# New positions for the side stages between the steps of a selective scan, and weights loaded one at a time

**Profiler page.** The page is one execution under the profiler, slowest core; times in us unless marked ns, Lnnn a source line. Parts: engine busy times, 40 slices in busy tenths (PEclk is TensorE's granted clock), DMA queues, the critical chain, the costliest instruction groups (busy, mean ns, idle before and its releaser), DMA issues.

```text
span 369.6 us, 4004 instructions; the slowest of 8 cores (356.8 to 369.6 us)
## 1 busy us (share of the span) xinstructions
PE 277.9 (75%) x1238; PEld 192.8 (52%) x1238; DVE 305.1 (83%) x469; ACT 204.3 (55%) x360; POOL 221.8 (60%) x192
## 2 busy tenths in 40 slices
PE   3936889399674558988998968754698389999774
PEld 3623345235343446765955634332476256897564
DVE  2662786959989689999789999999995998999534
ACT  1592644929989744259565345579443556534131
POOL 3328253727668779683669756669797974552411
PEclk9896996679985666999999999975579659999899
DMA  6249931100013421000310301120702111000100
GB/s 142 81 80 300 254 77 32 29 18 30 28 31 121 126 84 38 1 3 0 88 54 4 85 28 30 28 75 20 109 21 95 43 43 30 28 2 0 57 2 28
DMA packets 16005, 21.69 MB, mean 59 GB/s; under 512 B 2728, under 2 KB 10576, under 8 KB 15728
## 3 DMA queue, kind: packets, MB, share of 16 engines
q1 hardware_dynamic: 15984, 21.44, 21.9%
HBM read 20.29 MB, written 1.15 MB: 58 GB/s over the span
## 4 chain that ended last, share of the span: by engine, by line
DVE 35%; PE 27%; issue 15%; ACT 14%; DMA 4%; POOL 2%; SPq 1%; DVEq 0%; POOLq 0%; ACTq 0%
DVE hrows L880 19%; DVE y L893 10%; PE hT L573 4%; PE pre_ps L591 3%; PE moe_ps L860 3%; PE moe_ps L839 2%; PE side_ps L724 2%; PE pre_ps L596 2%; DMA win_s<-in_win 2%; ACT hid L1341 2%; DMA bconv_s<-in_bconv 2%; PE side_ps L699 2%; DVE pre_ps L932 2%; PE moe_ps L829 1%; POOL bu L1359 1%
## 5 line engine op out<-in xcount | busy, mean ns | idle before, releaser
L1359 POOL TENSOR_TENSOR bu<-xs,bbc 128x1024 f32<-128x1024 f32 (+2 forms) x66 | 151.0, 2292 | 67.7 <-DVE hrows L880 40.7
L1116 ACT ACTIVATE dA<-dt,nega 128x256 f32<-128x256 f32 (+1 forms) x180 | 93.3, 545 | 86.7 <-DVE hrows L880 86.5
L880 DVE TENSOR_TENSOR_SCAN hrows<-dA,carry,bu 128x256 f32<-128x256 f32 (+1 forms) x124 | 121.2, 995 | 3.6 <-POOL bu L1359 2.8
L573 PE MATMUL hT<-ident,hrows 128*128 128x128 f32 x512 | 91.6, 318 | 41.0 <-DVE y L893 22.6
L573 PEld LDWEIGHTS hT<-ident,hrows 128*128 128x128 f32 x512 | 68.7, 162 | 74.4 <-DVE hrows L880 33.9
L893 DVE SCALAR_TENSOR_TENSOR y<-hT,cT,y 128x512 f32<-128x512 f32 x128 | 93.2, 729 | 8.6 <-PE hT L573 8.5
L880 DVE TENSOR_TENSOR_SCAN hrows<-dA,bu 128x256 f32<-128x256 f32 x56 | 35.9, 674 | 6.7 <-ACT dA L1116 6.6
L839 PE MATMUL moe_ps<-xnT,m_s 128*128 128x512 f32 x64 | 34.4, 664 | 3.5 <-ACT hid L1329 3.0
L860 PE MATMUL moe_ps<-m_s,hid 128*128 128x256 f32 x128 | 30.1, 379 | 0.0
L1514 POOL TENSOR_TENSOR hid<-hid,grow 128x512 f32<-128x512 f32 x16 | 21.8, 1374 | 6.5 <-DMA grow<-g_rows 6.5
L860 PEld LDWEIGHTS moe_ps<-m_s,hid 128*128 128x128 f32 x128 | 23.9, 190 | 3.4 <-issue 0.5
(11 more groups left out here) (202 smaller groups left out, 390.1 us busy)
## 6 DMA issues: line engine op xcount, KB each, us to landing
bbc<-b_rows SPq DMA_DIRECT2D x32, 128.0 KB, 3.3
bbc<-b_rows SPq DMA_DIRECT2D x16, 256.0 KB, 3.3
grow<-g_rows SPq DMA_DIRECT2D x16, 256.0 KB, 3.3
m_s<-in_m SPq DMA_DIRECT2D x2, 1024.0 KB, 12.1
win_s<-in_win SPq DMA_DIRECT2D x2, 512.0 KB, 6.3
f_s<-in_f SPq DMA_DIRECT2D x2, 512.0 KB, 14.4
xres<-in_x SPq DMA_DIRECT2D x1, 1024.0 KB, 16.2
out_y<-h SPq DMA_DIRECT2D x3, 256.0 KB, 2.2
```

The lines of the kernel that those rows point to most:

```text
L573: t = pe.transpose(hT[i % NHT][:, g * P:(g + 1) * P], hrows[:, (q * G + g) % (GROUPS * G), at:at + P], ident[:, :])
L880: dve.tensor_tensor_scan(hrows[:, s % (GROUPS * G), 0:W[k]], dA_tile(s), bu_tile(i)[:, r, :], carry[:, n, g:g + 1] if k else 0.0, ALU.mult ...
L1116: act.activation(dA_tile(s), dt[:, g, held(k)], ACT.Exp, scale=nega[:, g, n:n + 1]).then_inc(s_dA, 1)
L1359: pool.tensor_tensor(bu_tile(i), xs[:, blk, held(k)], bbc[q % NBB][:, 0:W[k]].unsqueeze(1).to_broadcast([P, n, W[k]]), ALU.mult).then_inc( ...
```

**Starting point.**

| quantity | value |
|---|---|
| median time | 370.7 us |
| the profiled execution | 371.71 us |
| its span, slowest core | 369.6 us |
| spans of the 8 cores | 356.8 to 369.6 us |
| granted TensorE clock of the cores, share of full | 0.889 to 0.860 |
| VectorE (DVE) busy | 305.1 us, 83% |
| TensorE (PE) busy | 277.9 us, 75% |
| GpSimd (POOL) busy | 221.8 us, 60% |
| ScalarE (ACT) busy | 204.3 us, 55% |
| DVE busy in 20 to 40 us | 9.59 us |
| DVE busy in 60 to 80 us | 15.20 us |
| DVE busy in 200 to 230 us | 29.72 us |
| DVE busy in 350 to 370 us | 7.15 us |

**Computes.**

```python
xn = layernorm(x)                                   # x: 8 x 1024 x 256
# mamba branch
xs, z = split(xn @ in_proj_w.T)                     # 512 + 512 columns
xs = silu(causal_conv4(xs) + conv_b)
dt_r, Bm, Cm = split(xs @ x_proj_w.T)               # 16 + 16 + 16
dt = softplus(dt_r @ dt_proj_w.T + dt_proj_b)
h_t = exp(dt * A) * h_{t-1} + dt * Bm * xs          # 512 channels x 16 states, over 1024 tokens
y = (sum_n h * Cm + D * xs) * silu(z)
h = ln(y @ out_proj_w.T + xn)
attn = ln(leaky(h @ ffn_w1.T + b1) @ ffn_w2 + b2 + h)
# expert branch, dense over 8 experts, gates of the top 2
logits = cos(xn, centroids) + xn @ w_route.T
gates = softmax(top2(logits))
ffn = sum_e gates[e] * (gelu(xn @ w1[e] + b1[e]) @ w2[e] + b2[e])
return x + attn + ffn
```

**Change tried.** Two things change. In SyncE's `fill` the gate half of the input projection (win_s, 512 KB) and the first expert weights (m1, 1 MB) are issued ahead of the wait for the B rows, and not behind it; the second expert weights (m2, 1 MB) move to `rest`, whose loads are no longer issued together at slot 1 but one at a time, each at a slot of its own. And nearly every number in the table SLOT is another one. Cut to the loads and to the entries that bear on the first 60 us:

```diff
-    "pe_turn_x": ((-3.99, -3.99), (54,)),
-    "pe_in": ((-5.97, -5.96, 6, 6.02), (58, 62)),
-    "pe_z": ((-6, 6.01, 6.03, 10, 89.01, 90.01, 92, 94),),
-    "pe_cent": ((10.01,),),
-    "pe_route": ((10.02,), (99,)),
+    "pe_turn_x": ((2.99, -9.48), (46.05,)),
+    "pe_in": ((-2.97, -7, 6, 6.01), (59.03, 63)),
+    "pe_z": ((-3.98, 6.01, 7.05, 11.06, 89.07, 90.1, 92.58, 94.07),),
+    "pe_cent": ((11.96,),),
+    "pe_route": ((-7.45,), (99.01,)),
...
-    "act_turn_x": ((-1, -1), (48.01,)),
-    "act_in": ((2, 3, 4.01, 6.01), (57, 63)),
-    "act_begin": ((-6,),),
-    "act_silu": ((16,), (80,)),
+    "act_turn_x": ((-5.96, -6.51), (48.47,)),
+    "act_in": ((-0.48, 1.02, 4.53, 6.05), (61.52, 63.04)),
+    "act_begin": ((-24.98,),),
+    "act_silu": ((14.45,), (79.96,)),
...
-    "dve_cent": ((-2, 9),),
-    "dve_logit": ((10,), (99,)),
+    "dve_cent": ((-4, 9.53),),
+    "dve_logit": ((11.56,), (100.54,)),
...
-    "pool_inv": ((-1,), (75,)),
+    "pool_inv": ((-7.91,), (81.53,)),
...
+    "sp_rest": ((15, 11, 3, 6.01, 17.05, 11.55, 13.05, 12.54, 20.54, 23.54),),
...
-        N_WIN, N_WFIRST, N_WREST, N_WMOE = 3 * 16, 7 * 16, 8 * 16, 2 * 16
+        N_WIN, N_WFIRST, N_WREST, N_WMOE = 3 * 16, 7 * 16, 9 * 16, 16
...
                 for k in range(1, NP):
                     load_x(k)
+                eng.dma_start(win_s[:, :, DI:], win[:, :, DI:]).then_inc(s_wz, 16)
+                eng.dma_start(m1_s[:, :, :, :], m1).then_inc(s_wmoe, 16)
                 w.wait_ge(s_brows, 1)
                 eng.dma_start(b_dram[:, tokens(0)], brows[DTR:DTR + DS, 0:W[0]]).then_inc(s_bdram, 16)
-                for q in range(2):
+                for q in range(NBB):
                     spread_b(q)
-                eng.dma_start(win_s[:, :, DI:], win[:, :, DI:]).then_inc(s_wz, 16)
-                eng.dma_start(m1_s[:, :, :, :], m1).then_inc(s_wmoe, 16)
-                eng.dma_start(m2_s[:, :, :], m2).then_inc(s_wmoe, 16)

             def rest():
-                yield 1
-                for dst, src in ((mb2_s[:, :], mb2), (wout_s[:, :, :], wout), (fb2_s[:, :], fb2), (f1_s[:, :, :], f1),
-                                 (fb1_s[:, :], fb1), (f2_s[:, :, :], f2), (ln1_col[:, :, :], ln1_rows), (ln2_s[:, :], ln2)):
+                at = row("sp_rest", 0)
+                for (dst, src) in ((mb2_s[:, :], mb2), (wout_s[:, :, :], wout), (fb2_s[:, :], fb2), (f1_s[:, :, :], f1),
+                                   (fb1_s[:, :], fb1), (f2_s[:, :, :], f2), (ln1_col[:, :, :], ln1_rows),
+                                   (ln2_s[:, :], ln2), (m2_s[:, :, :], m2)):
+                    yield next(at)
                     eng.dma_start(dst, src).then_inc(s_wrest, 16)
+                yield next(at)
                 eng.dma_start(xres[:, :, :], x_t).then_inc(s_xres, 16)
```

More of the change, by code:

```diff
@@ L44 @@
-    "pe_f2": ((85.01, 87.01), (170.01, 175, 178.01, 182)),
-    "pe_cent": ((10.01,),),
-    "pe_route": ((10.02,), (99,)),
-    "pe_m1": ((10.03, 14, 26.01, 28, 34.01, 38.01, 42.01, 46.01), (100, 102, 103, 105, 107, 109, 111, 112)),
-    "pe_gate": ((48,), (114,)),
-    "pe_m2": ((73, 74, 75.01, 79, 83.01, 89.01, 95, 97), (158, 164, 170, 178, 186, 186.01, 186.02, 190)),
-    "act_turn_x": ((-1, -1), (48.01,)),
-    "act_in": ((2, 3, 4.01, 6.01), (57, 63)),
-    "act_begin": ((-6,),),
-    "act_silu": ((16,), (80,)),
@@ L55 @@
[L55 to L69, removed]
-    "dve_cent": ((-2, 9),),
-    "dve_logit": ((10,), (99,)),
-    "dve_tap": ((3, 3.01, 4.02, 4.03, 4.04, 4.05, 6, 6.01, 6.02, 8, 8.01, 8.02), (61, 62.01, 62.01, 62.01, 62.01, 62.01, 65, 71.01, 71.02, 71.03, 71.04, 71.05)),
-    "dve_soft": ((42, 45), (88,)),
-    "dve_cT": ((49,), (91,)),
@@ L76 @@
[L76 to L88, removed]
@@ L89 @@
-    "pool_aff": ((94,), (222.01, 231.01)),
-    "pool_res": ((93,), (215.03, 223.03)),
-    "pool_inv": ((-1,), (75,)),
[L92 to L100, removed]
@@ L101 @@
-    "sp_out": ((96,), (192, 200.01)),
+    "pe_turn_x": ((2.99, -9.48), (46.05,)),
+    "pe_in": ((-2.97, -7, 6, 6.01), (59.03, 63)),
+    "pe_x": ((19.5, 20.01, 16.02, 25.98), (81.51, 81, 78.52, 77.51)),
+    "pe_dt": ((27, 30.49, 34, 36), (83.44, 85.95)),
+    "pe_skip": ((40.5, 46.01, 47.04, 51.01), (88.99, 89.48)),
+    "pe_turn_c": ((33.04,), (91.5,)),
+    "pe_z": ((-3.98, 6.01, 7.05, 11.06, 89.07, 90.1, 92.58, 94.07),),
+    "pe_turn_y": ((67, 68.01), (131.51, 132.51, 136.98, 139.5)),
+    "pe_out": ((71.03,), (134.48, 131.49)),
@@ new lines @@
+    "pe_turn_h": ((76.53,), (150, 153)),
+    "pe_f1": ((78.5, 80.01), (155, 156.5, 162.53, 167.5)),
+    "pe_f2": ((84.99, 87.99), (170.03, 174.49, 178.49, 182.98)),
+    "pe_cent": ((11.96,),),
+    "pe_route": ((-7.45,), (99.01,)),
+    "pe_m1": ((2.03, 14, 26.01, 28, 34.01, 38.01, 42.51, 46.51), (100, 102, 104.03, 106.01, 108.01, 110.01, 112.98, 114.01)),
+    "pe_gate": ((47.5,), (115.98,)),
+    "pe_m2": ((73, 74.02, 75.01, 79.02, 83.03, 89.53, 95.54, 97.54), (150, 160, 169.98, 177, 186.5, 185.03, 176.02, 190)),
@@ new lines @@
+    "act_turn_x": ((-5.96, -6.51), (48.47,)),
+    "act_in": ((-0.48, 1.02, 4.53, 6.05), (61.52, 63.04)),
+    "act_begin": ((-24.98,),),
+    "act_silu": ((14.45,), (79.96,)),
+    "act_skip": ((13, 18.5, 19.5, 21.52), (78, 73, 76.45, 80.94)),
+    "act_keep": ((21.55,), (76.59,)),
+    "act_dt": ((24.5, 30, 34, 38.5), (84.03, 87.53)),
+    "act_soft": ((37.01, 40.01), (63.51,)),
+    "act_yin": ((40.01, 41, 44.01, 47), (72.04, 82.05)),
+    "act_z": ((4.01, 6, 8, 11.49, 87.99, 89.5, 92.52, 101.53),),
@@ new lines @@
+    "act_yT": ((68.52, 64), (132, 123.5, 125.5, 127.54)),
+    "act_norm1": ((75.57,), (146.97, 143.96)),
+    "act_h": ((68.52,), (128.97, 150.02)),
+    "act_f1": ((78.99, 84.03), (153.52, 159.06, 161.53, 166.04)),
+    "act_norm2": ((96.01,), (196.49, 209.99)),
+    "act_gex": ((33.51,), (100.99,)),
+    "act_m1": ((14.03, 17.07, 23, 29, 36.99, 39.51, 40.52, 43.49), (100, 103.02, 103.01, 105.01, 107.01, 110.01, 111.99, 114.01)),
+    "act_gate": ((46.02,), (80.48,)),
+    "act_gelu": ((48.01,), (120.5,)),
@@ new lines @@
+    "dve_cent": ((-4, 9.53),),
+    "dve_logit": ((11.56,), (100.54,)),
+    "dve_tap": ((3, 3.01, 4.01, 4.02, 4.03, 4.03, 5.99, 6, 6.01, 7.99, 8.49, 8.5), (61.01, 62.02, 62.02, 62.02, 62.02, 62.02, 65.01, 72.02, 69.03, 69.04, 69.05, 69.02)),
+    "dve_soft": ((40, 44.02), (89.03,)),
+    "dve_cT": ((50.54,), (93.51,)),
+    "dve_res1": ((73.02,), (135.49, 141.01)),
+    "dve_stat1": ((55.5, 74.49), (114.98, 133.53, 143.04)),
+    "dve_res2": ((88.05,), (175.5, 183.51)),
+    "dve_stat2": ((88.01, 90.51), (170, 166.01, 175.56)),
@@ new lines @@
+    "dve_top": ((23.58,), (102.01,)),
+    "dve_sum": ((37.52,), (106.52,)),
+    "dve_fin": ((80.01, 98.49), (181, 191.47)),
+    "pool_pad": ((-18.47,), (16.58,)),
+    "pool_u": ((44.04, 39.54), (113.98,)),
+    "pool_yz": ((66.99, 64), (132.49, 130.97, 126.01, 122.04)),
+    "pool_rs1": ((73.99,), (147.52,)),
+    "pool_rs2": ((88.97,), (217.47,)),
+    "pool_aff": ((97.52,), (201.55, 213.52)),
+    "pool_res": ((90.45,), (230.55, 245.58)),
+    "pool_inv": ((-7.91,), (81.53,)),
+    "pool_logit": ((23.02,), (101.56,)),
@@ new lines @@
+    "pool_top": ((-6.99,), (76.97,)),
+    "pool_mask": ((32.49,), (100.01,)),
+    "pool_gate": ((44.97,), (114,)),
+    "pool_mg": ((52.53, 56, 60.01, 59.54, 62.02, 62.51, 67.02, 68.52), (122, 119.5, 116.01, 134.51, 139.53, 129.03, 115.52, 134.49)),
+    "sp_rest": ((15, 11, 3, 6.01, 17.05, 11.55, 13.05, 12.54, 20.54, 23.54),),
+    "sp_b": ((30.01,), (79.97,)),
+    "sp_gate": ((59.49,), (123.41,)),
+    "sp_grow": ((60, 56.01, 61.05, 63.04, 64, 67.03, 64.03, 65), (109.02, 116.48, 121.49, 122.97, 126.96, 142.47, 145.48, 147.49)),
@@ L102 @@
+    "sp_out": ((97.53,), (188.52, 220.5)),
 }
@@ L494, in main @@
             def main(slot):
-                if slot >= 0 and slot % G == 0 and slot // G + 2 < NQ:
-                    spread_b(slot // G + 2)
+                if slot > 0 and slot % G == 0 and slot // G + NBB - 1 < NQ:
+                    spread_b(slot // G + NBB - 1)
             def load_x(k):
```

**After the run.** The kernel now needs 2.9% less time.

The kernel after takes 361.88 us (median of four runs, 361.17 to 363.74), beside 371.25 us of the kernel before on the same chip. The ratio is 0.9711 with a 95% interval of 0.9657 to 0.9764: 2.9% faster (2.5% by the two medians).

What follows compares the result with a forecast made beforehand. The first 60 us were taken as bound by a chain through weight loads and TensorE, not VectorE. The sum: 370.7 - 7 (first tap) - 2 (logit slot) + 1 (shifted waits) = 362.7 us, range 355.5 to 369.0.

Steps and rivals of the forecast that it cites:

- The early weight load: Start of the kernel: gate half issued ahead of the B bounce moves the first convolution tap from 38.83 to about 32 us: 7 us.
- No new wait at the first scans: Four scans before the first tap: they move earlier too, centroid norm asked of GpSimd before the products; no new wait expected.
- A later slot for the gate logits: VectorE in the first 60 us: the later logit slot saves about half of two waits of 2.35 us, some 2 us.
- Faster broadcasts of B: Remaining weights spread over slots 3 to 24 free the queue for B; GpSimd waits 26.8 us, VectorE hardly sees it: nothing counted.
- Everything behind carries the same work: Rest of the kernel behind the changed start: same work as before, with only 1 us taken off the gain.
- The 1 us for shifted waits: Behind the start: 1 us taken off the gain for waits that shift there.
- Clock: Whole kernel: cores differ by 12.8 us with granted clock (0.860 to 0.889); a denser start could move it either way.
- The slower rival: Start: 1.5 MB ahead of the B bounce still occupies queues at 20 us; first scan 5 us late, about 375 us; slower 0.10.

**Why the time was close although several steps failed.**

The prediction of 362.7 us (range 355.5 to 369.0) lies 0.8 us from the 361.88 us measured. That it lies so near is luck in part: several terms of its sum were off, and in both directions. The sum was built on the load order, with everything behind it unchanged; that is not where most of the gain came from. The main cause is the new positions together with the early loads, in three stretches of the first 36 of the 192 scan steps. Rebuilt on the kernel before, the new loads with five positions at the start brought the scan of step 36 forward by 5.1 us, the spread projection of x by 2.8 us more, and three gate positions, which leave GpSimd idle beside four scans, by 3.2 us more: 11.1 us, where the whole change gives 11.3 us. (These are starts of steps in one profiled execution of each kernel; the kernel with all three parts took 364.38 us, median of four.)

**The early weight load: 7 us in the forecast, 1.7 us alone; the first step that failed.** The forecast had TensorE stand 7.65 us for the gate half of the input projection, compute a first tile of it and only then go on to the second piece, whose first convolution tap VectorE waited for. The chain was read rightly, though 7.65 us is the load's share of it; TensorE itself stood 6.98 us. In the kernel after it stands no more, the first gate tile starts at 22.46 us (forecast near 23) and the first convolution tap at 32.74 us (forecast about 32). The mistake was to take this end for the load's own work. With the loads alone the gate tile started at 22.64 us, but the tap only at 36.16 us in place of 38.83, scans gained 1.7 us, and the kernel took 369.79 us (ratio 0.9942, 0.9884 to 1.0001). When one wait is taken away the next in line ends last: here ScalarE's copy of the projection, issued behind a dA (the scan's first input, which ScalarE makes), and then GpSimd's copy of the convolution's margin, which ran at 34.45 us behind a product. With five positions added, the tap came at 32.09 us and step 12 came 5.5 us earlier. Yet the load is needed too: with the new positions and the old loads ScalarE, which now has the second piece's turn ahead of its dA, stood 8.27 us, the first scans began 6.6 us late, and that kernel took 365.82 us.

The Trainium skill, "PSUM — Partial Sum Buffer", section "Engine vs sequencer instructions", says that the queues of ScalarE, VectorE and GpSimd are strictly first in, first out. The trace agrees: a margin copy of 0.20 us started at 34.45 us, at the end of a product of 2.35 us ahead of it (32.17 us).

**No new wait at the first scans: not held, and small.** With the margin copy and the norms now in front of GpSimd's first products, the first scans wait 2.34 and 0.60 us for these products (bu, the scan's second input). The centroid norm's own wait fell from 4.48 to 0.46 us, so the two together still win 1.1 us.

**A later slot for the gate logits saves half of two waits of 2.35 us, some 2 us: too much.** The wait for the logits fell from 2.35 to 0.58 us, and the scans gained 2.3 us between steps 6 and 12 (3.3 to 5.6 us ahead of before). But the second wait is one for rows that TensorE turns, and it grew from 2.35 to 3.08 us: 4.70 us became 3.66 on the slowest core, and by the medians of the eight cores 1.46 and 1.73 us became 0.23 and 3.06. At step 16 the lead was down to 4.9 us.

**Faster broadcasts of B count for nothing: right early, not shown late.** GpSimd's waits for them fell from 26.8 to 10.5 us, while VectorE's waits for GpSimd's products stayed near 3 us in either kernel. But one broadcast of 9.24 us stands on the chain of waits at 245 us.

**"Everything behind carries the same work": the second step that failed.** The instructions are the same 469 on VectorE, but they cost 295.7 in place of 305.1 us. The eight scans of 256 columns that read both operands from SBUF took 1421 ns on average while GpSimd's products lay across them, and 670 ns once none did: 6.1 us less. Four longer scans and the softplus products give 2.7 us more. The step also took the stretch from 62 us on for full, where the page showed VectorE busy in 15.20 of the 20 us from 60 to 80 us: a block of eight matmuls of the projection of x on TensorE (5.62 us) and a wait of 4.25 us for dA lay at its end.

The Trainium skill, "SBUF — State Buffer", section "SBUF: two separate sides", says that a VectorE instruction with two SBUF inputs and a GpSimd one that reads SBUF take a shared pair of ports as an exclusive lock, and that the second to start waits until the first is done. The traces agree: of 252 such scans of 256 columns that began while a product ran, 251 ended 0.54 to 0.56 us after it, the 452 others lasted 656 to 690 ns, and scans with one operand in PSUM were spared (674 and 675 ns on average in the two kernels).

Not every microsecond of shorter scans counts. Putting the three gate positions back cost 3.4 us at step 36 for 2.1 us of VectorE's time. Putting GpSimd's expert products back to their old places, which brings its other products under the next four scans from SBUF, cost VectorE 2.9 us in one pair (4.17 in place of 1.26 us) and moved the next scan by 0.07 us, since a wait for ScalarE's dA shrank from 5.46 to 2.16 us.

**The 1 us for shifted waits: too small.** The lead was 13.0 us at step 60 and 14.0 us at step 132, and 7.2 us at step 138. There a broadcast of B took 9.24 us on the chain, TensorE ran at a granted clock of 0.50 and VectorE waited 3.37 and 4.12 us for it. With the output stage's old positions the kernel gave back 4.3 us there, 2.5 us less, and ended at most 1.2 us earlier on cores of like clock, so the loss is not mainly theirs. On the eight cores of the kernel after, these six steps took, on the whole, the longer the later the broadcast landed and the lower the clock was (12.0 us at 0.77, 16.7 us at 0.65); what share each has is open.

A gain in the same steps was hidden by the clock. Between steps 60 and 100 the kernel before took 85.8 us at a granted clock of 0.91. The new positions there took 81.6 to 82.1 us at 0.90 to 0.92, in the kernel with the old loads and in the one with the old output stage: some 3.7 us less. The kernel after was profiled at 0.75 to 0.80 in that stretch and took 86.0 to 86.3 us. Which positions bring this gain, and the 1.7 us between steps 36 and 60, no run isolated.

**The sum.** Load and logits were to give 9 us; step 12 came 5.6 us earlier. Between steps 12 and 36 came 5.7 us that were not in the sum, by step 132 another 2.7 us, and then a loss of 6.8 us where 1 us was allowed. That makes 7.2 us in the two profiled executions (the medians differ by 9.4 us), where 8 were forecast. The errors cancel, and that the time fits is luck to that extent.

**Clock.** The prediction left open how a denser start would move the clock. On cores of like granted clock the change is worth 13 to 14 us (350.0 against 362.95 us over 0.85, 355.9 against 369.8 us at 0.80 to 0.85); its median moved by 9.4 us, with 25 of its 32 core spans in the lower class and only 4 in the higher, where the kernel before had 107 and 182. Whether the new order brings the lower clock stays open: with the output stage put back, 28 of 48 spans were in the higher class.

**The slower rival** had the queues still full at 20 us and the first scan 5 us late. It did not occur: step 0 came 0.1 us earlier than before.

**What to carry to other kernels.**

When a load is moved up, follow the order of each engine behind it to the next thing that would end last, and move that too; the first wait on the chain is worth only its distance to the second. Where VectorE reads both inputs from SBUF, look at what GpSimd runs beside it before calling the work unchanged: the mean of one shape, split by where its operands lie, shows the price. And test with one part put back whether the freed time reaches the next instruction, since it may only lengthen a wait for another engine. Before a stretch is called lost or won, compare it on cores of like granted clock.

**What the runs showed of the hardware that was not expected.**

- A 128x256 scan with both inputs in SBUF that begins while GpSimd makes a product ends 0.54 to 0.56 us after that product (251 of 252 scans), so that it takes up to 2.57 us in place of some 0.67; the delay shows in the profile as a longer instruction, not as idle time before it. The eight such scans of the slowest core took 1421 ns on average before the change and 670 ns after it, and a pair 4.17 us at worst. With dA in PSUM such a scan takes 674 and 676 ns on average beside a product and 673 and 674 ns without one. GpSimd pays too: a product of 2.35 us took 2.79 us, and a copy of 0.19 us up to 1.20 us, when it began inside such a scan.
- The same gate tile takes TensorE 3.75 us after 6.96 us of standing still, and 1.98 us when it follows other matmuls without a pause.
- Cores of one kernel differ by 6 to 9 us in span, in one kernel by 1.7, with the mean clock they were granted: 362.95 us over 0.85 against 369.80 us between 0.80 and 0.85 before the change. So two single cores of one and the same kernel can differ by 2%.
